# Sending tokens to their experts by gathers from a token table instead of scatters and a read back

## The chip, the cores and the metric

The kernel runs on one core of a Trainium2 chip. The metric is device time in microseconds, the median of several runs. A core has five engines with an instruction queue each: TensorE (PE in the views, its weight loads PEld), VectorE (DVE), ScalarE (ACT), GpSimd (POOL) and SyncE (SP, which here only issues DMAs). They wait for each other through semaphores, and DMAs raise semaphores when their data has landed.

## The reference

One decoder layer on `x` (32 x 56 tokens of 128 numbers, 1792 tokens): self-attention, cross-attention against 32 x 1500 context rows, and a mixture of eight experts, each part added to its input and normalised. The change lies in the experts:

```python
logits = xf @ w_router + b_router
gates = softmax(logits)
topv, topi = top_k(gates, 2)                  # two experts a token
cap = int(1.25 * n / e)                       # 280 slots an expert
onehot = one_hot(topi.reshape(-1), e)
pos = cumsum(onehot)[..., e_flat] - 1         # a token's place with its expert
keep = pos < cap
buf = zeros((e, cap, d)).at[e_flat, posc].add(where(keep, xf[tok], 0))
h = gelu(einsum('ecd,edf->ecf', buf, w1) + b1)
out = einsum('ecf,efd->ecd', h, w2) + b2
y = sum over the two experts of a token, weighted by gate where kept
```

## The kernel before

Three functions follow each other, each a block in which the five engines run their own programs. `self_attention` and `cross_attention` take the first 993 us of the profiled execution. `mix_and_experts` takes the rest, and the change is in it. Tokens lie in 16 tiles of 112 rows (NT, TP); the 8 x 280 = 2240 slots of the experts lie in 20 tiles of 112 rows (NQ). A product on fp32 data shows in the trace as two instructions, so a block of four products is a group of x8.

Up to the slots: the attention output is mixed and normalised into `x2` (L1530). TensorE turns `x2` and multiplies it by the router (L1379, L1385); VectorE finds the two best experts of each token and, with two products that count the tokens ahead (L1390, L1391), a slot number for each token and choice, as floats in `rowf` (L1572) and as integers in `row` (L1573). A slot beyond an expert's capacity gets a number out of range, and the DMA leaves that row out.

Dispatch: ScalarE has copied `x2` twice into `xs` and put behind each row the place `dest` to which its result is to go back (L1461, L1462). GpSimd issues 32 indirect DMAs, one for each tile and choice, that write the 112 rows of `xs` to `queue` in DRAM at their slots (L1326). When all 32 have landed (`sent`), SyncE reads `queue` back into `xb` by five DMAs of four slot tiles each (L1302). TensorE turns these (L1397) into five PSUM banks, ScalarE copies them to `xbT` (L1465), and TensorE waits for all five copies (L1401).

Experts: for each expert e, `hidden(e)` is four products of 280 columns (L1408), ScalarE's Gelu follows each (L1472), and `outcome(e)` is four accumulating products (L1416) into one of two PSUM banks, which VectorE copies out to `obT` (L1590). TensorE's order is hidden(0), hidden(1), outcome(0), hidden(2), outcome(1) and so on; between them it turns finished slot tiles back into rows, two tiles at a time (L1437), VectorE copies these to `xb` (L1595), and GpSimd scatters each tile to its places in `made` (L1335), 20 indirect DMAs.

End: when all 20 have landed (`placed`), SyncE loads `made` into `picked` (L1306), VectorE and ScalarE weight, add and normalise in four groups, and SyncE stores the result (L1311).

No scheduler is at work: each engine's order is the order of the code.

Of the kernel before, what the change touches and what calls it, by code (L numbers as in the profile page):

```python
# [21 lines left out]
F32 = mybir.dt.float32  # L22
F32R = mybir.dt.float32r
U32 = mybir.dt.uint32
# [10 lines left out]
N = B * T  # L35
# [18 lines left out]
FAR = 2 * SLOTS  # L54
FT = F // 128
# [20 lines left out]
          ("dest", TOPK * NT)]  # L76
# [1137 lines left out]
def mix_and_experts(nc, psum, wt, ct, x1, o_dram, queue, made, ins, out):  # L1214

    w1, b1, w2, b2 = ins
    queue_rows = queue.rearrange("(j p) d -> p j d", p=TP)
# [6 lines left out]
    with ExitStack() as ctx:  # L1224
# [17 lines left out]
        row = k.sb("c_row", [TP, TOPK, NT], U32)  # L1242
        back = k.sb("c_back", [TP, NQ], U32)
        wk = k.sb("c_wk", [TP, TOPK, NT])
# [5 lines left out]
        xb = k.sb("c_xb", [TP, NQ, D + 1])  # L1250
# [6 lines left out]
        xs = o[0:TP].rearrange("p b c t -> p (b c t)")[:, 0:TOPK * NT * (D + 1)]\  # L1257
                    .rearrange("p (n t d) -> p n t d", n=TOPK, t=NT)
        y = att

# [9 lines left out]
        e_in, e_out, sel_made, p_made, rows_made = (  # L1270
            k.sem("c_e_in"), k.sem("c_e_out"), k.sem("c_sel"), k.sem("c_p_made"), k.sem("c_rows"))
        cleared, zeroed, sent = k.sem("c_cleared"), k.sem("c_zeroed"), k.sem("c_sent")
# [5 lines left out]
        placed, xs_made, back_made, shifted = (k.sem("c_placed"), k.sem("c_xs_made"), k.sem("c_back_made"),  # L1278
                                               k.sem("c_shifted"))
# [5 lines left out]
        @block.sync  # L1285
        def _(sp):
            for n in range(4):
                sp.dma_start(o[:, 4 * n:4 * n + 4].rearrange("p b c t -> p b (c t)"),
                             o_dram[4 * n:4 * n + 4].rearrange("b p c s t -> p b (c s t)")).then_inc(got_o[n], 16)

            sp.wait_ge(cleared, 1)
            sp.dma_start(queue_rows, xb[:]).then_inc(zeroed, 16)

            for n in range(TOPK):
                sp.dma_start(made_rows[:, n], xb[:, 0:NT, 0:D]).then_inc(zeroed, 16)
# [16 lines left out]
            sp.wait_ge(zeroed, 16 * (1 + TOPK))  # L1312
            sp.wait_ge(stored, 64)

        @block.gpsimd
        def _(pool):

            pool.wait_ge(cT_made, 4)
            pool.tensor_tensor(gated[:], gated[:], x1[:], ALU.subtract).then_inc(less_made, 1)

            pool.wait_ge(rows_made, 1)
            pool.wait_ge(xs_made, 3)
            pool.wait_ge(zeroed, 16 * (1 + TOPK))
            for t in range(NT):
                for n in range(TOPK):
                    pool.indirect_dma_start(  # L1326
                        out=queue, out_offset=bass.IndirectOffsetOnAxis(ap=row[:, n, t:t + 1], axis=0),
                        in_=xs[:, n, t, :], in_offset=None, bounds_check=SLOTS - 1, oob_is_err=False)\
                        .then_inc(sent, 16)

            for n in range(NQ // 2):
                pool.wait_ge(back_made, n // 2 + 1)
                pool.wait_ge(zT_out, n + 1)
                for j in range(2 * n, 2 * n + 2):
                    pool.indirect_dma_start(  # L1335
                        out=made, out_offset=bass.IndirectOffsetOnAxis(ap=back[:, j:j + 1], axis=0),
                        in_=xb[:, j, 0:D], in_offset=None, bounds_check=TOPK * N - 1, oob_is_err=False)\
                        .then_inc(placed, 16)

# [19 lines left out]
        def _(pe):  # L1359
# [34 lines left out]
            for j in range(NQ):  # L1394
                if j % 4 == 0:
                    pe.wait_ge(queued[j // 4], 16)
                mm = pe.transpose(psum[:, 3 + j // 4, (j % 4) * TP:(j % 4 + 1) * TP], xb[:, j, 0:D], ident[0:TP, 0:TP])  # L1397
                if j % 4 == 3:
                    mm.then_inc(bT_made, 1)
            pe.wait_ge(got_f, 64)  # L1400
            pe.wait_ge(bT_out, NQ // 4)  # L1401

            def hidden(e):
                for f in range(FT):
                    if e >= 1:

                        pe.wait_ge(h_out, FT * (e - 1) + f + 1)
                    pe.matmul(psum[:, f, 0:CAP], w1s[:, e, f * 128:(f + 1) * 128], xbT[:, e * CAP:(e + 1) * CAP],  # L1408
                              start=True, stop=True).then_inc(h_made, 1)

            def outcome(e):
                if e >= 2:
                    pe.wait_ge(z_out, e - 1)
                for f in range(FT):
                    pe.wait_ge(h_out, FT * e + f + 1)
                    mm = pe.matmul(psum[:, 4 + e % 2, 0:CAP], w2s[:, e, f, :], hid[:, e % 2, f, :],  # L1416
                                   start=(f == 0), stop=(f == FT - 1))
                mm.then_inc(z_made, 1)

            turned = 0  # L1420
            for e in range(E + 1):
                if e < E:
                    hidden(e)
                if e >= 1:
                    outcome(e - 1)

                whole = e - 1 if e < E else E
                if e == E:
                    pe.wait_ge(z_out, E)
                elif whole > 0:  # L1430
                    pe.wait_ge(z_out, whole)
                while whole > 0 and turned < NQ and (turned + 2) * TP <= whole * CAP:
                    n = turned // 2
                    if n >= 2:
                        pe.wait_ge(zT_out, n - 1)
                    for j in range(2):
                        mm = pe.transpose(psum[0:TP, 6 + n % 2, j * D:(j + 1) * D],  # L1437
                                          obT[:, (turned + j) * TP:(turned + j + 1) * TP], ident)
                    mm.then_inc(zT_made, 1)
                    turned += 2  # L1440

        @block.scalar
        def _(act):
# [16 lines left out]
            for n in range(TOPK):  # L1460
                act.copy(xs[:, n, :, 0:D], x2[:]).then_inc(xs_made, 1)  # L1461
            act.copy(xs[:, :, :, D], C("dest")[0:TP].rearrange("p (n t) -> p n t", n=TOPK)).then_inc(xs_made, 1)  # L1462
            for n in range(NQ // 4):
                act.wait_ge(bT_made, n + 1)
                act.copy(xbT[:, n * SEG:(n + 1) * SEG], psum[:, 3 + n, 0:SEG]).then_inc(bT_out, 1)  # L1465
            act.wait_ge(got_f, 64)
            for e in range(E):
                for f in range(FT):
# [30 lines left out]
        def _(dve):  # L1499
            own = Own(dve, own_v)  # L1500
            own.mark(dve.memset(xb[:], 0.0))
            own.settle()
            dve.memset(xb[:, :, D], float(2 * TOPK * N)).then_inc(cleared, 1)
# [69 lines left out]
            dve.tensor_copy(row[:], rowf[:]).then_inc(rows_made, 1)  # L1573
# [14 lines left out]
            def expert_out(e):  # L1588
                dve.wait_ge(z_made, e + 1)
                dve.tensor_scalar(obT[:, e * CAP:(e + 1) * CAP], psum[:, 4 + e % 2, 0:CAP], b2s[:, e:e + 1], None,  # L1590
                                  ALU.add).then_inc(z_out, 1)

            def rows_out(n):
                dve.wait_ge(zT_made, n + 1)
                dve.tensor_copy(xb[:, 2 * n:2 * n + 2, 0:D],  # L1595
# [3 lines left out]
            for n in range(NQ // 4):  # L1599
                dve.wait_ge(queued[n], 16)  # L1600
                dve.tensor_copy(back[:, 4 * n:4 * n + 4], xb[:, 4 * n:4 * n + 4, D]).then_inc(back_made, 1)
            dve.wait_ge(bT_made, NQ // 4)
# [39 lines left out]
def decoder_layer(nc, x_rows, x_cols, ctx_in, wpack, cpack, rope, hats, nodes, w1, b1, w2, b2, out):  # L1642
# [3 lines left out]
    queue = nc.dram_tensor("queue", [SLOTS, D + 1], F32, kind="Internal").ap()  # L1646
    made = nc.dram_tensor("made", [TOPK * N, D], F32, kind="Internal").ap()
    with ExitStack() as ctx:
# [18 lines left out]
        mix_and_experts(nc, psum, wt, ct, x1, o_dram, queue, made, (w1, b1, w2, b2), out)  # L1667
# [27 lines left out]
def constants():  # L1695
# [26 lines left out]
    put("dest", np.arange(TP)[:, None] + TP * np.arange(TOPK * NT)[None, :])  # L1722
# [59 lines left out]
```

## Time and profile before

| | |
|---|---|
| median of 3 runs | 1176.86 us (1171.98 to 1177.06) |
| the profiled execution, its own time | 1178.07 us |
| its span, first to last instruction | 1176.3 us |
| TensorE busy, share of the span | 83% |
| VectorE, ScalarE, GpSimd busy | 68%, 65%, 66% |
| mean granted TensorE clock | 0.910 of full speed |

All engines are well used over the span as a whole, but these shares are means over stages: in the last 120 us most of them stand idle most of the time. The chain that ended last, the engines' timelines in that stretch and tables by stage tell what a change there is worth. Times in the rows count from the start of the span.

### The profile page before, as it was taken

The numbers are of one execution on the slowest core, as the hardware profiler recorded it, in microseconds if no ns is written. First come the engines' busy times: TensorE is split into PE (matmuls) and PEld (weight loads), VectorE is DVE, ScalarE is ACT, GpSimd is POOL, SyncE is SP. The second block draws the span as 40 slices with busy tenths as digits, with TensorE's granted clock in tenths as the row PEclk, the third lists the DMA queues.
The fourth block names the chain that finished last, engine by engine and source line by source line (L and its number), as shares of the span: only waits on it lengthen the run. The fifth ranks groups of instructions, "written<-read, shape, count | busy, mean of one in ns | idle before, by whom it ended". The sixth has DMA issues, their size and how long they took to land. (4 is left out here: it accounts for less than half of the span.)

```text
span 1176.3 us, 32140 instructions
## 1 busy us (share of the span) xinstructions
PE 972.0 (83%) x11004; PEld 707.0 (60%) x11004; DVE 801.3 (68%) x1919; ACT 764.8 (65%) x1272; POOL 772.8 (66%) x686
## 2 busy tenths in 40 slices
PE   6985479999999999999999999999999996630580
PEld 4544246677777776777776677777777774530360
DVE  6554387888888888788888878888888650660024
ACT  5543247778888877888887778878877764220334
POOL 6532387888877878888787888878888740107250
PEclk8786599999999999999999999999999999955695
DMA  6101545676666666666666666666666663901214
GB/s 212 55 17 35 105 109 148 164 185 180 169 177 170 165 159 180 174 175 177 166 169 157 177 173 181 173 166 171 158 170 159 152 164 120 310 1 37 42 32 101
DMA packets 85960, 168.54 MB, mean 143 GB/s; under 512 B 25706, under 2 KB 49690, under 8 KB 85400
## 3 DMA queue, kind: packets, MB, share of 16 engines
q1 hardware_dynamic: 83672, 164.67, 53.9%
q0 software_dynamic: 1664, 2.31, 0.7%
q10 hardware_dynamic: 576, 0.92, 0.2%
q8 instruction: 30, 0.49, 0.2%
q14 instruction: 18, 0.15, 0.0%
HBM read 80.50 MB, written 13.95 MB: 80 GB/s over the span
## 5 line engine op out<-in xcount | busy, mean ns | idle before, releaser
L1112 DVE TENSOR_REDUCE b_mx<-psum 128x1 f32<-128x500 f32 x672 | 427.3, 671 | 121.7 <-PE psum L1017 114.9
L1072 ACT ACTIVATE b_prob<-psum 125x896 f32<-125x896 f32 x384 | 352.1, 918 | 112.6 <-PE psum L967 111.8
L1017 PE MATMUL psum<-b_khi,b_qmax 128*128 128x500 f32 x672 | 246.6, 420 | 37.2 <-DVE b_mx L1112 31.1
L967 PE MATMUL psum<-b_qstack,b_stack 123*125 123x224 f32 x1536 | 261.0, 292 | 5.1 <-ACT b_prob L1072 1.5
L967 PEld LDWEIGHTS psum<-b_qstack,b_stack 123*125 123x125 f32 x1536 | 199.5, 188 | 45.5 <-issue 36.5
L1179 POOL TENSOR_TENSOR b_kt<-b_kt,tab 128x500 f32<-128x500 f32 x96 | 120.4, 1254 | 120.0 <-DVE b_kt L1120 120.0
L950 PEld LDWEIGHTS psum<-b_prob,cross_vx 125*32 125x32 f32 x6144 | 141.1, 110 | 86.8 <-issue 80.1
L950 PE MATMUL psum<-b_prob,cross_vx 125*32 125x112 f32 x6144 | 188.4, 263 | 1.5 <-ACT b_o L1055 0.9
L200 ACT ACTIVATE xin<-xin,ctx_shift,ctx_rstd 125x128 f32<-125x128 f32 x384 | 170.1, 488 | 28.5 <-POOL ctx_shift L192 28.5
L1172 POOL TENSOR_TENSOR b_qstack<-b_qs,ct 96x896 fp32r<-96x896 f32 x96 | 159.8, 1679 | 0.0
L1017 PEld LDWEIGHTS psum<-b_khi,b_qmax 128*128 128x128 f32 x672 | 112.5, 192 | 72.5 <-DVE b_mx L1112 67.3
L1187 POOL TENSOR_TENSOR b_klo<-b_kt,b_khi 128x500 fp32r<-128x500 f32 x96 | 121.6, 1267 | 28.0 <-ACT b_khi L1063 27.8
L1182 POOL TENSOR_TENSOR b_kt<-b_kt 128x500 f32<-128x500 f32 x96 | 120.3, 1253 | 7.5
L993 PE MATMUL psum<-b_xT,wt 128*128 128x500 f32 x192 | 108.6, 648 | 7.4 <-ACT b_xT L1091 4.4
L1005 PEld LDWEIGHTS psum<-wt,b_xT 128*125 128x125 f32 x768 | 99.2, 189 | 8.9 <-DVE b_kt L1120 1.4
L1005 PE MATMUL psum<-wt,b_xT 128*125 128x128 f32 x768 | 100.2, 274 | 0.9 <-DVE b_kt L1120 0.9
L1127 DVE BATCH_NORM_STATS2 ctx_stats<-xin 125x6 f32<-125x128 f32 x372 | 87.7, 277 | 10.8 <-PEq L216 5.7
L1119 DVE TENSOR_TENSOR b_kt<-psum,tab 128x500 f32<-128x500 f32 x96 | 64.6, 673 | 38.4 <-PE psum L993 38.4
L1091 ACT ACTIVATE b_xT<-psum,wt 128x500 f32<-128x500 f32 x96 | 73.6, 766 | 24.5 <-PE psum L980 24.5
L1081 ACT COPY cross_vx<-psum 125x512 f32<-125x512 f32 x96 | 56.8, 592 | 44.1 <-PE psum L1005 44.1
L192 POOL TENSOR_TENSOR ctx_rstd<-ctx_scaled,whole 125x12 f32<-125x12 f32 x32 | 73.0, 2281 | 2.5
L1120 DVE STREAM_SHUFFLE b_kt<-psum 128x500 f32<-128x500 f32 x96 | 69.2, 721 | 0.0
(190 smaller groups left out, 987.7 us busy)
## 6 DMA issues: line engine op xcount, KB each, us to landing
b_stack<-b_khi SPq DMA_DIRECT2D x256, 187.5 KB, 3.1
b_qstack<-bias_nodes SPq DMA_DIRECT2D x384, 91.0 KB
xin<-ctx_in SPq DMA_DIRECT2D x96, 256.0 KB, 3.5
b_stack<-b_klo SPq DMA_DIRECT2D x128, 187.5 KB, 3.5
c_w<-w SPq DMA_DIRECT2D x2, 2048.0 KB, 11.9
o_sums<-b_o SPq DMA_DIRECT2D x16, 224.0 KB, 3.0
c_o<-o_sums SPq DMA_DIRECT2D x4, 896.0 KB, 7.8
b_qs<-xq_split SPq DMA_DIRECT2D x96, 28.0 KB, 1.9
```

The lines of the kernel that those rows point to most:

```text
L200: act.activation(x, x, ACT.Identity, bias=at["shift"][:, c:c + 1], scale=at["rstd"][:, c:c + 1])\
L950: mm = pe.matmul(psum[32 * j:32 * j + 32, BV, half * OC:(half + 1) * OC], vx[:, n % 2, c, VH * VW * g:VH * VW * g + 32], prob[:, c % 4, OC ...
L967: mm = pe.matmul(psum[0:CH, 2 * (c % 2) + g // 2, GC * (g % 2):GC * (g % 2 + 1)], stack[0:97 + 2 * HAT, n % 2, g, c * CH:(c + 1) * CH], qs ...
L993: pe.matmul(psum[:, BX, 0:KB], W("xk"), xT[:, n % 2, r * KB:(r + 1) * KB], start=True, stop=True).then_inc(k_made, 1)
L1005: mm = pe.matmul(psum[0:CH, BX, c * D:(c + 1) * D], xT[:, n % 2, at:at + CH], W("xv"), start=True, stop=True)
L1017: pe.matmul(psum[:, BK + (seq(0, n) * NU + j) % 2, 0:KB], qmax[:, n % 2, :, :].rearrange("p h q -> p (h q)")[:, 128 * m:128 * (m + 1)], kh ...
L1072: act.activation(prob[:, c % 4, :].rearrange("p (a c) -> p a c", a=2), psum[0:CH, 2 * (c % 2):2 * (c % 2) + 2, 0:HALF], ACT.Exp).then_inc( ...
L1112: dve.tensor_reduce(mx[:, m, r:r + 1], psum[:, BK + (seq(0, n) * NU + j) % 2, 0:KB], AX.X, ALU.max)\
L1172: pool.tensor_tensor(qstack[0:96, n % 2, j, :, :].rearrange("p g (h q) -> p g h q", h=GH), strided(qs[:, n % 2, :, :], [[T, NG], [0, GH], ...
L1179: pool.tensor_tensor(t[:, 1, :], t[:, 1, :], tab[:, 1, r * KB:(r + 1) * KB], ALU.mult)\
L1182: pool.tensor_tensor(t[:, 0, :], t[:, 0, :], t[:, 1, :], ALU.add).then_inc(k_sum, 1)
L1187: pool.tensor_tensor(klo[:, n % 2, cols], kt[:, r, 0, :], khi[:, n % 2, cols].bitcast(F32), ALU.subtract).then_inc(k_split, 1)
```

## The change

The direction is turned round: instead of writing each token to its slot, the kernel finds for each slot the token that belongs there and fetches it.

For each of the 32 tiles-and-choices q, VectorE works out in which slot tile each of its 112 tokens falls (`reached`, `block_of`, `inside`) and at which row of that tile (`within`). `hot[:, q]` is a 112 x 112 one-hot matrix in bf16 (token by row of a slot tile), `parts[:, q]` holds for each token its number plus one, split into a high and a low part so that bf16 holds both exactly, in the column of its slot tile. 32 accumulating products on TensorE give for each slot the two parts of the place `dest`, zero where the slot is empty. VectorE makes of them `back` (where the result goes) and `pick` (which token to fetch; out of range for an empty slot, which keeps the zeros of `xb`). SyncE has stored `x2` as a table `tokens` in DRAM. GpSimd issues 20 gathers, one for each slot tile, straight into `xb`.

The waits change too: the groups of four slot tiles are turned one at a time through one PSUM bank between the experts' products, and expert e waits only for the groups that hold its slots. `outcome` has one bank instead of two. `queue`, `xs`, their clearing and copies, and the read back are gone; the constants pack has 165 more columns.

```diff
-            sp.dma_start(queue_rows, xb[:]).then_inc(zeroed, 16)
...
-            sp.wait_ge(sent, 16 * TOPK * NT)
-            for n in range(NQ // 4):
-                sp.dma_start(xb[:, 4 * n:4 * n + 4, :], queue_rows[:, 4 * n:4 * n + 4, :]).then_inc(queued[n], 16)
+            sp.wait_ge(x2_made, NT)
+            for n in range(4):
+                sp.dma_start(token_rows[:, 4 * n:4 * n + 4, :], x2[:, 4 * n:4 * n + 4, :]).then_inc(kept, 16)
...
-            pool.wait_ge(rows_made, 1)
-            pool.wait_ge(xs_made, 3)
-            pool.wait_ge(zeroed, 16 * (1 + TOPK))
-            for t in range(NT):
-                for n in range(TOPK):
-                    pool.indirect_dma_start(
-                        out=queue, out_offset=bass.IndirectOffsetOnAxis(ap=row[:, n, t:t + 1], axis=0),
-                        in_=xs[:, n, t, :], in_offset=None, bounds_check=SLOTS - 1, oob_is_err=False)\
-                        .then_inc(sent, 16)
+            pool.wait_ge(index_made, 1)
+            pool.wait_ge(kept, 64)
+            pool.wait_ge(zeroed, 16 * TOPK)
+            for j in range(NQ):
+                pool.indirect_dma_start(
+                    out=xb[:, j, :], out_offset=None, in_=tokens,
+                    in_offset=bass.IndirectOffsetOnAxis(ap=pick[:, j:j + 1], axis=0), bounds_check=N - 1,
+                    oob_is_err=False).then_inc(queued[j // 4], 16)
...
+        GROUPS = [-(-(e + 1) * CAP // (4 * TP)) for e in range(E)]
...
+            for q in range(TOPK * NT):
+                if q % 8 == 0:
+                    pe.wait_ge(hot_made, q // 8 + 1)
+                mm = pe.matmul(psum[0:TP, 3, 0:2 * NQ], hot[:, q, :], parts[:, q, :], start=(q == 0),
+                               stop=(q == TOPK * NT - 1))
+            mm.then_inc(found_made, 1)
             pe.wait_ge(got_f, 64)
-            pe.wait_ge(bT_out, NQ // 4)
+
+            def turn_in(n):
+                pe.wait_ge(queued[n], 64)
+                positive(pe, bT_out, n)
+                for i in range(4):
+                    mm = pe.transpose(psum[:, 5, i * TP:(i + 1) * TP], xb[:, 4 * n + i, :], ident[0:TP, 0:TP])
+                mm.then_inc(bT_made, 1)
...
             def outcome(e):
-                if e >= 2:
-                    pe.wait_ge(z_out, e - 1)
+                positive(pe, z_out, e)
...
-                    mm = pe.matmul(psum[:, 4 + e % 2, 0:CAP], w2s[:, e, f, :], hid[:, e % 2, f, :],
+                    mm = pe.matmul(psum[:, 4, 0:CAP], w2s[:, e, f, :], hid[:, e % 2, f, :],
...
+                    while brought < GROUPS[e]:
+                        turn_in(brought)
+                        brought += 1
                     hidden(e)
+                    if e + 1 < E and brought < GROUPS[e + 1]:
+                        turn_in(brought)
+                        brought += 1
...
-            for n in range(TOPK):
-                act.copy(xs[:, n, :, 0:D], x2[:]).then_inc(xs_made, 1)
...
+            for q in range(0, Q, 8):
+                dve.tensor_tensor(hot[:, q:q + 8, :], strided(C("within")[0:TP], [[0, 8], [1, TP]]),
+                                  strided(within[:, q:q + 8], [[1, 8], [0, TP]]), ALU.is_equal).then_inc(hot_made, 1)
+            dve.wait_ge(found_made, 1)
```

TensorE's instructions from the counting products (L1390, L1391; L1399, L1400 after) to the third expert stand before like this, the transposes of all 20 slot tiles ahead of the first `hidden` (`c_xbT` as input):

```order
L1391 MATMUL psum<-c_rt,ct 112x128
L1397 MATMUL psum<-ct,c_xb 128x112 x20
L1408 MATMUL psum<-c_xbT,c_w 128x280 x8
L1416 MATMUL psum<-c_hid,c_w 128x280 x4
L1408 MATMUL psum<-c_xbT,c_w 128x280 x4
L1416 MATMUL psum<-c_hid,c_w 128x280 x4
```

And after:

```order
L1400 MATMUL psum<-c_rt,ct 112x128
L1406 MATMUL psum<-c_parts,c_hot 112x40 x32
L1415 MATMUL psum<-ct,c_xb 128x112 x4
L1426 MATMUL psum<-c_xbT,c_w 128x280 x4
L1415 MATMUL psum<-ct,c_xb 128x112 x4
L1426 MATMUL psum<-c_xbT,c_w 128x280 x4
L1433 MATMUL psum<-c_hid,c_w 128x280 x4
L1426 MATMUL psum<-c_xbT,c_w 128x280 x4
L1415 MATMUL psum<-ct,c_xb 128x112 x4
L1433 MATMUL psum<-c_hid,c_w 128x280 x4
```

The 32 one-hot products have come in ahead, and the 20 transposes have moved apart: four ahead of hidden(0), four between hidden(0) and hidden(1), four behind hidden(2), and so on.

On VectorE, behind the slot numbers (`c_rowf`), before: one cast, and then the gate weights.

```order
L1572 TENSOR_REDUCE c_rowf<-c_rt 112x32
L1573 CAST c_row<-c_rowf 112x32
L1575 SCALAR_TENSOR_TENSOR c_rt<-c_rt 112x128
L1578 TENSOR_TENSOR c_rt<-c_rt 112x128 x2
L1580 TENSOR_REDUCE c_wk<-c_rt 112x32
```

And after (`c_o` is the memory in which `reached` and `inside` lie):

```order
L1592 TENSOR_REDUCE c_rowf<-c_rt 112x32
L1595 TENSOR_TENSOR c_o<-c_rowf,ct 112x672
L1597 TENSOR_REDUCE c_block_of<-c_o 112x32
L1598 TENSOR_TENSOR c_o<-c_o 112x640
L1599 SCALAR_TENSOR_TENSOR c_within<-c_block_of,c_rowf 112x32
L1602 TENSOR_TENSOR c_parts<-c_o,ct 112x32x20 x2
L1606 TENSOR_TENSOR c_hot<-ct,c_within 112x896 x4
L1609 COPY c_found<-psum 112x40
L1610 SCALAR_TENSOR_TENSOR c_found<-c_found 112x20
L1612 TENSOR_SCALAR c_found<-c_found 112x20
L1613 SCALAR_TENSOR_TENSOR c_found<-c_found 112x20
L1615 TENSOR_SCALAR c_found<-c_found 112x20
```

The gate weights (L1575 and on) have moved behind the last cast, and 18 instructions stand where the one cast stood (behind these rows come one more step on `c_found`, L1616, and the casts to `back` and `pick`, L1617 and L1618).

## Rows read from the trace of the kernel before

**Rows 1.** Chain that ended last, in order of time: start us, us, what.
```profile
1025.01 2.30 DVE c_gated L1528
...
1037.31 1.32 PE psum L1385 x8
...
1055.70 0.43 DVE c_rowf L1572
...
1096.18 2.06 DMA queue<-c_o,c_row
...
1099.69 5.03 DMA c_xb<-queue
1104.77 1.77 PE psum L1397 x8
1106.56 0.54 ACT c_xbT L1465
1107.24 5.66 PE psum L1408 x16
...
1114.79 1.89 PE psum L1408 x8
...
1118.56 0.22 PE psum L1437 x2
...
1149.44 2.30 DMA made<-c_xb,c_back
```

**Rows 2.** GpSimd's timeline: start, us, instruction, [idle before and what ended it].
```profile
1057.27 1.15 POOL L1326 DMA_INDIRECT queue<-c_o,c_row  x1 [36.17 <-DVE c_row L1573]
1058.72 0.94 POOL L1326 DMA_INDIRECT queue<-c_o,c_row  x1 [0.30 <-issue]
...
1121.55 0.94 POOL L1335 DMA_INDIRECT made<-c_xb,c_back  x1 [0.31 <-issue]
```

**Rows 3.** By stretch: length, busy us of each engine (count), PEclk, DMA share, GB/s.
```profile
1056.30:1098.20 41.90, 0.00 (x0) 0.00 (x0) 1.93 (x9) 0.00 (x0) 30.42 (x32) 0.50 0.10 28
...
1107.20:1138.80 31.60, 31.56 (x134) 25.20 (x135) 5.06 (x13) 16.29 (x33) 10.66 (x12) 0.95 0.07 20
```

**Rows 4.** TensorE's timeline, the last expert's second block.
```profile
1138.80 2.05 PE L1416 MATMUL psum<-c_hid,c_w 128*128 128x280 f32 x8
```

**Rows 5.** VectorE's timeline: reductions, small linked steps, copy out, 512 columns.
```profile
1055.70 0.42 DVE L1572 TENSOR_REDUCE c_rowf<-c_rt 112x32 f32<-112x256 f32 x1
1056.15 0.18 DVE L1573 CAST c_row<-c_rowf 112x32 uint32<-112x32 f32 x1
...
1057.54 0.17 DVE L1581 TENSOR_TENSOR c_col<-c_wk 112x16 f32<-112x16 f32 x1
1057.75 0.17 DVE L1582 TENSOR_SCALAR c_col<-c_col 112x16 f32<-112x16 f32 x1
...
1138.79 0.51 DVE L1590 TENSOR_SCALAR c_obT<-psum,c_b 128x280 f32<-128x280 f32 x1 [3.15 <-PE psum L1416]
...
1157.16 0.69 DVE L1628 TENSOR_TENSOR c_att<-c_att,c_o 112x512 f32<-112x512 f32 x1 [0.30 <-ACT c_o L1484]
```

**Rows 6.** TensorE by stretch: length, busy us (count), granted clock, DMA share, GB/s.
```profile
1036.00:1038.00 2.00, 2.00 (x13) 0.50 0.04 8
...
1110.00:1111.00 1.00, 1.00 (x4) 0.71 0.00 0
1111.00:1112.00 1.00, 1.00 (x6) 1.00 0.00 0
```

**Rows 7.** DMA issues: what, queue, kind, count, KB each, median us to landing.
```profile
c_o<-made SPq DMA_DIRECT2D x8, 224.0 KB, 4.6
queue<-c_xb SPq DMA_DIRECT2D x1, 1128.8 KB, 15.6
...
ct<-cpack SPq DMA_DIRECT2D x1, 306.0 KB, 4.0
```

**Rows 8.** ScalarE's timeline, the copies to `xs`.
```profile
1043.51 3.68 ACT L1461 COPY c_o<-c_x 112x2048 f32<-112x2048 f32 x2
```

More of the change, by code:

```diff
@@ L54 @@
 FAR = 2 * SLOTS
+PART = 64
+NOWHERE = 4 * N
 FT = F // 128
@@ L75 @@
           ("cosa", HD), ("sina", HD), ("before", TP), ("ones", TP), ("iota", E), ("slot", E),
-          ("dest", TOPK * NT)]
+          ("edge", NQ + 1), ("within", TP), ("high", TOPK * NT), ("low", TOPK * NT)]
 def columns(cols):
@@ L1211, in _, with mix_and_experts @@
             periods(pool, period)
-def mix_and_experts(nc, psum, wt, ct, x1, o_dram, queue, made, ins, out):
+def mix_and_experts(nc, psum, wt, ct, x1, o_dram, tokens, made, ins, out):
     w1, b1, w2, b2 = ins
-    queue_rows = queue.rearrange("(j p) d -> p j d", p=TP)
+    token_rows = tokens.rearrange("(t p) d -> p t d", p=TP)
     made_rows = made.rearrange("(n t p) d -> p n t d", n=TOPK, p=TP)
@@ L1241, in mix_and_experts @@
         rowf = k.sb("c_rowf", [TP, TOPK, NT])
-        row = k.sb("c_row", [TP, TOPK, NT], U32)
+        block_of = k.sb("c_block_of", [TP, TOPK * NT])
+        within = k.sb("c_within", [TP, TOPK * NT])
+        parts = k.sb("c_parts", [TP, TOPK * NT, 2 * NQ], BF16)
+        hot = k.sb("c_hot", [TP, TOPK * NT, TP], BF16)
+        found = k.sb("c_found", [TP, 6, NQ])
         back = k.sb("c_back", [TP, NQ], U32)
+        pick = k.sb("c_pick", [TP, NQ], U32)
         wk = k.sb("c_wk", [TP, TOPK, NT])
@@ L1392, in _ @@
               .then_inc(p_made, 1)
[L1394 to L1399, printed above, removed]
-            pe.wait_ge(got_f, 64)
-            pe.wait_ge(bT_out, NQ // 4)
+            for q in range(TOPK * NT):
[4 more added lines that the diff above has]
+            mm.then_inc(found_made, 1)
+            pe.wait_ge(got_f, 64)
+            def turn_in(n):
[4 more added lines that the diff above has]
+                mm.then_inc(bT_made, 1)
             def hidden(e):
+                pe.wait_ge(bT_out, GROUPS[e])
                 for f in range(FT):
+                    if e == 0 and f == 3:
+                        pe.wait_ge(index_made, 1)
                     if e >= 1:
@@ L1458, in _ @@
             act.activation(rt[:, 1, :, :], rt[:, 0, :, :], ACT.Exp).then_inc(e_out, 1)
-            for n in range(TOPK):
-                act.copy(xs[:, n, :, 0:D], x2[:]).then_inc(xs_made, 1)
[L1462 to L1465, printed above, removed]
             act.wait_ge(got_f, 64)
+            brought = 0
             for e in range(E):
+                while brought < GROUPS[e]:
+                    act.wait_ge(bT_made, brought + 1)
+                    act.copy(xbT[:, brought * SEG:(brought + 1) * SEG], psum[:, 5, 0:SEG]).then_inc(bT_out, 1)
+                    brought += 1
                 for f in range(FT):
@@ L1500, in _ @@
             own = Own(dve, own_v)
-            own.mark(dve.memset(xb[:], 0.0))
-            own.settle()
-            dve.memset(xb[:, :, D], float(2 * TOPK * N)).then_inc(cleared, 1)
+            dve.memset(xb[:], 0.0).then_inc(cleared, 1)
             for t in range(NT):
@@ L1572, in _ @@
             own.link(dve.tensor_reduce(rowf[:], rt[:, 2:4, :, :], AX.X, ALU.add))
-            dve.tensor_copy(row[:], rowf[:]).then_inc(rows_made, 1)
+            Q = TOPK * NT
+            slot = rowf[:].rearrange("p n t -> p (n t)")
+            own.link(dve.tensor_tensor(reached, strided(slot, [[1, Q], [0, NQ + 1]]),
+                                       strided(C("edge")[0:TP], [[0, Q], [1, NQ + 1]]), ALU.is_ge))
+            own.mark(dve.tensor_reduce(block_of[:], reached[:, :, 1:NQ], AX.X, ALU.add))
@@ new lines, in _ @@
+            own.link(dve.tensor_tensor(inside, reached[:, :, 0:NQ], reached[:, :, 1:NQ + 1], ALU.subtract))
+            own.mark(dve.scalar_tensor_tensor(out=within[:], in0=block_of[:], scalar=-float(TP), in1=slot,
+                                              op0=ALU.mult, op1=ALU.add))
+            for m, name in enumerate(("high", "low")):
+                own.mark(dve.tensor_tensor(parts[:, :, m * NQ:(m + 1) * NQ], inside,
+                                           strided(C(name)[0:TP], [[1, Q], [0, NQ]]), ALU.mult))
@@ new lines, in _ @@
+            own.settle()
+            for q in range(0, Q, 8):
+                dve.tensor_tensor(hot[:, q:q + 8, :], strided(C("within")[0:TP], [[0, 8], [1, TP]]),
+                                  strided(within[:, q:q + 8], [[1, 8], [0, TP]]), ALU.is_equal).then_inc(hot_made, 1)
+            dve.wait_ge(found_made, 1)
+            own.link(dve.tensor_copy(found[:, 0:2, :], psum[0:TP, 3, 0:2 * NQ].rearrange("p (m j) -> p m j", m=2)))
+            own.link(dve.scalar_tensor_tensor(out=found[:, 2, :], in0=found[:, 0, :], scalar=float(PART),
+                                              in1=found[:, 1, :], op0=ALU.mult, op1=ALU.add))
@@ new lines, in _ @@
+            own.link(dve.tensor_scalar(found[:, 3, :], found[:, 2, :], 0.0, float(NOWHERE), ALU.is_equal, ALU.mult))
+            own.link(dve.scalar_tensor_tensor(out=found[:, 4, :], in0=found[:, 2, :], scalar=-1.0, in1=found[:, 3, :],
+                                              op0=ALU.add, op1=ALU.add))
+            own.link(dve.tensor_scalar(found[:, 5, :], found[:, 4, :], float(N), -float(N), ALU.is_ge, ALU.mult))
+            own.link(dve.tensor_tensor(found[:, 5, :], found[:, 5, :], found[:, 4, :], ALU.add))
@@ L1575, in _ @@
+            own.link(dve.tensor_copy(back[:], found[:, 4, :]))
+            dve.tensor_copy(pick[:], found[:, 5, :]).then_inc(index_made, 1)
             own.link(dve.scalar_tensor_tensor(out=rt[:, 4, :, :], in0=rt[:, 4, :, :], scalar=float(CAP),
@@ L1594, in rows_out @@
                 dve.wait_ge(zT_made, n + 1)
-                dve.tensor_copy(xb[:, 2 * n:2 * n + 2, 0:D],
+                dve.wait_ge(bT_made, (2 * n + 1) // 4 + 1)
+                dve.tensor_copy(xb[:, 2 * n:2 * n + 2, :],
                                 psum[0:TP, 6 + n % 2, 0:2 * D].rearrange("p (t d) -> p t d", t=2)).then_inc(zT_out, 1)
[L1599 to L1602, printed above, removed]
             done = 0
@@ L1645, in decoder_layer @@
     o_dram = nc.dram_tensor("o_sums", [NT, 128, 2 * VH, 2, T], F32, kind="Internal").ap()
-    queue = nc.dram_tensor("queue", [SLOTS, D + 1], F32, kind="Internal").ap()
+    tokens = nc.dram_tensor("tokens", [N, D], F32, kind="Internal").ap()
     made = nc.dram_tensor("made", [TOPK * N, D], F32, kind="Internal").ap()
@@ L1666, in decoder_layer @@
         cross_attention(nc, psum, wt, ct, xq_split, (hat_dram, node_dram), o_dram, start, ctx_in)
-        mix_and_experts(nc, psum, wt, ct, x1, o_dram, queue, made, (w1, b1, w2, b2), out)
+        mix_and_experts(nc, psum, wt, ct, x1, o_dram, tokens, made, (w1, b1, w2, b2), out)
 def resize_weights(n_in, n_out):
@@ L1720, in constants @@
     put("slot", np.tile(np.arange(E) * CAP, (128, 1)))
-    put("dest", np.arange(TP)[:, None] + TP * np.arange(TOPK * NT)[None, :])
+    dest = 1 + np.arange(TP)[:, None] + TP * np.arange(TOPK * NT)[None, :]
+    put("high", dest // PART)
+    put("low", dest % PART)
+    put("edge", np.tile(TP * np.arange(NQ + 1), (128, 1)))
+    put("within", np.tile(np.arange(TP), (128, 1)))
     ck, sk, _ = rotary(S, HD)
```

31 lines of the change are left out of this document (17 added, 14 removed).

## The prediction

> **What bounds the kernel now.** I read the chain that ended last first, in order of time, then each engine's own timeline over the same stretch. The first 1056 us (two attentions, mixing, the router's scores) contain nothing that the change touches on the chain, so the whole argument lies in the last 120 us. The reader is to see four stages there [rows 1]. The slot numbers are ready as floats at 1056.13 and as integers at 1056.33 (the cast at 1056.15 lasts 0.18). Then the chain is GpSimd alone: 32 scatters from 1057.27, one every 1.25 us, of which 0.94 us is busy and 0.30 the gap behind it [rows 2]; only the first took 1.15. While that goes on TensorE does nothing and its granted clock stands at 0.50, the lower of its two levels (1.2 GHz) [rows 3]. The last scatter begins at 1096.18, lands 2.06 us later, the queue comes back by 5.03 us of DMA, and the first expert's product starts at 1107.24 [rows 1]. From the index to the first product is thus 1107.24 − 1056.33 = 50.91 us. The third stage is TensorE: 31.60 us with 31.56 busy [rows 3], 1.89 us for each block of four products (eight instructions) and eight experts of two blocks [rows 1]. The fourth is the end: GpSimd's last scatters to `made` trail the last expert, whose second block begins at 1138.80 [rows 4], and the last one lands at 1149.44 + 2.30 = 1151.74 [rows 1]. That is 12.94 us after the block began.
>
> **What the change does to these stages.** I follow four moments: index, first product (h0), last expert's second block (o7), last landing.
>
> *Index.* VectorE gets 18 instructions between the float slots and the two integer lists, where there was one cast. Its price per column comes from two tensor operations of different width: 512 columns 0.69 us, 2048 columns 2.30 us [rows 1, 5], so 1.05 ns a column. That gives 0.86 for 672 columns, 0.82 for 640 and 1.09 for 896. A reduction over 256 columns took 0.42, so over 608 it costs 0.42 + 352 x 1.05 ns = 0.79; small linked operations start 0.21 apart [rows 5]. Up to the first one-hot tile: 0.86 + 0.79 + 0.82 + 0.19 + 2 x 0.82 + 1.09 = 5.4 us, 5.3 with the overlap of unlinked neighbours. Then 32 one-hot products run on TensorE against the other three tiles on VectorE. No bf16 product of 112 weight columns and 40 moving columns is in the trace. The nearest is the router's: 8 moving columns, 1.32 us for 8 instructions at the same low clock, 0.165 us each; from above I take the transposes of 112 columns, 1.77 us for 8, 0.22 each [rows 1]; from below, VectorE's tiles: the last ends 3 x 1.04 = 3.1 us after the first, and 8 products behind it, if each cost half a router's, add 0.7. So 3.8 to 7.1 us, and I take 32 x 0.165 = 5.3, TensorE being a little behind VectorE. Eight small operations on the found numbers follow: 8 x 0.21 = 1.7, and 0.1 for the signal. Index at 1056.12 + 5.3 + 5.3 + 0.1 + 1.7 = 1068.5 (1067.0 to 1070.3), 12.2 us later than now.
>
> The Trainium skill's page "TensorE: Matmul & The Clock Gate" (LDWEIGHTS) prices a weight load at its columns over 1.2 GHz, 93 ns for 112. By that VectorE's tiles would set this stage and the index would come an estimated 1.4 us sooner; the router's row stands against it.
>
> *First product.* A gather of 112 rows of 512 bytes is not in the trace. The nearest rows are the 52 indirect scatters: 112 rows each, and the first 32 with 129 columns go at the same 1.25 us as the 20 with 128 [rows 2]. I take 1.25. A lower end would be the 0.94 without the gap; no indirect row is dearer than 1.15 + 0.30, so dearer prices are rivals below. The first follows the index by 0.94 us, as now (1057.27 − 1056.33). The fourth begins 0.94 + 1.45 + 2 x 1.25 = 4.9 us after the index and lands 2.06 later, at 6.95. Four transposes at the low clock take 0.88, the copy with its two signals 0.10 + 0.54 + 0.14 [rows 1]. So h0 comes 8.6 us behind the index, at 1077.1, where it was 1107.24: **30.1 us earlier**. The wait for all five groups is gone, and with it the read back.
>
> *Experts.* Groups land every 5.0 us, at 6.95, 11.95, 16.95, 21.95 and 26.95 behind the index. Expert e needs (e+1) x 280 slots, so groups 1, 2, 2, 3, 4, 4, 5, 5. Two blocks and transposes cost about 4.3 us per expert against 3.1 us of gathers (20 x 1.25 / 8), so after the second group TensorE is the slower and is the bound again. Walking the new order: h0 at the low clock 8.6 to 12.4; the second group's transposes and copy to 14.0; h1 to 15.9, then o0, h2 to 19.7, where the third group has been there since 16.95; the fourth is wanted at 24.1 and the fifth at 32.6, 2 and 5.6 us after they land. Three things make this stretch longer than now. First, h0 and h1 together took 5.66 us [rows 1], with the rise of the clock at about 1110.6 in them [rows 6]; now 3.78 + 0.88 + 0.7 + 1.89 = 7.25, so +1.6. Second, the transposes of groups 3 to 5 stand between the blocks, 3 x 0.44 = +1.3 (two at full clock take 0.22 [rows 1]). Third, `outcome` has one PSUM bank where it had two: for e up to 6 the copy out (0.51 us [rows 5]) lies behind the next `hidden` of 1.89, but the last has none, +0.6. From h0 to o7 31.56 + 3.5 = 35.1 us.
>
> *End.* GpSimd is free of gathers 26 us behind the index; the first scatter to `made` could start at 22, and at 1.25 against TensorE's pace the queue has caught up by the third pair (30). So the end hangs on the last expert as now: 12.94. Landing at 1077.1 + 35.1 + 12.9 = 1125.1 instead of 1151.74.
>
> *At nothing.* The token table (four DMAs from `x2` once it is made, near 1037) must be there at 1068; a load of the same 224 KB takes 4.6 us to land [rows 7]. ScalarE's copies to `xs` were not waited for: 3.68 us that end 9 us before the slots [rows 8]. The DMA that clears `queue` (1128.8 KB [rows 7]) ran under the mixing stage. The 165 more columns of `ct` are 84 KB on a load of 306 KB that takes 4.0 us [rows 7], an estimate of at most 0.3 us at the start. The change removes 12 indirect DMAs (15 us of GpSimd), which is in the sum already.
>
> **Sum.** 50.91 − 12.2 − 8.6 = 30.1 gained to h0, 3.5 given back: **26.6 us**. The profiled execution took 1178.07, so 1151.5 by its own time. That one is 1.2 above the median of 1176.86, so I predict 1150.3. Differences under 0.5% (6 us) I count as no change, about what a measurement of this kernel can tell.
>
> **Rivals.**
> A, gathers dearer: at 2.0 us each GpSimd is the bound, its last gather is issued 41 us behind the index, 20 scatters take 25 more and land 2.3 later: 1068.5 + 68.4 = 1136.9, 1163 in all. For it: no row shows a gather. Against: scatter prices do not move with width.
> B, other side: GpSimd holds every gather until its rows have landed, 1.25 + 2.06 = 3.3 us each. Then 0.9 + 66 + 25 + 2.3 = 94 us behind the index, 1162.7, 11 us later than now: 1189, slower. It decides from 2.75 us per gather (0.9 + 55 + 25 + 2.3 = 83.2 = 1151.7 − 1068.5). Against: the scatters follow each other at 1.25 while each takes 2.06 to land.
> C, the clock stays low: TensorE takes transposes, waits for a copy, and starts blocks in pieces. Router and mixed transposes kept it busy from 1036 to 1038 at 0.50 without a rise; dense products from 1107.2 raised it at 1110.6 [rows 6]. If it never rose, 15 more blocks at 3.78 instead of 1.89 (28 us) and the transposes put the end some 31 us later: 1182. Against: after 8.6 there is always a dense block running. One late rise costs 2 us and is in my range.
> The same page (HAM oscillation) tells of a kernel whose products came in bursts between DMA waits and began every burst at the low clock; that is C by rule. By the trace the clock rose after one dense stretch, and here the waits end with the second group.
>
> **Chances.** My forecast (1143 to 1158, from index 1067 to 1070, clock rise 2 us either way, runs 5 us apart) 0.80; A and prices between 0.09; C 0.04; B 0.03; better than 1143 0.04 (gathers near 0.94, cheap one-hots). For 8 in 10 with room for part of A I give 1143 to 1162. Faster 0.93, same 0.04 (C, within 0.5%), slower 0.03 (B).
>
> **What would show it.** Gathers 1.25 apart; first gather near 1069.4; h0 near 1077; TensorE without waits for DMA from the third group on; clock at full from h1; last scatter landed near 1125 and 24.6 us after it unchanged. I am wrong if the gathers stand more than 1.5 apart, if one-hots take over 8 us, or if TensorE's blocks take 3.8 us past 1083.

## The result and the profile after

| | before | after |
|---|---|---|
| median | 1176.96 us of 4 runs (1171.98 to 1178.83) | 1150.6 us of 4 runs (1148.77 to 1152.32) |
| ratio to before, 95% interval | | 0.9757 [0.9729, 0.9784] |
| profiled execution: span | 1176.3 us | 1147.0 us |
| mean granted TensorE clock | 0.910 | 0.924 |

The forecast was 1150.3 in a range of 1143 to 1162. The two profiled spans differ by 29.3 us, of which 1.4 lie ahead of the change (the slot numbers are ready at 1056.13 and 1054.71); that part of the program is the same, and over the profiles of this study it ended anywhere from 1050.8 to 1060.5. So from here on I count from the moment when the float slot numbers are ready ("slots") to the end of the span: 120.2 us before, 92.3 after, 27.9 less.

The chain of the changed kernel from the slots to the first expert, in order of time (start us, us, what):

```profile
1054.28 0.43 DVE c_rowf L1592
...
1058.87 4.11 DVE c_hot L1606 x4
...
1063.03 0.95 PE psum L1406 x8
...
1065.51 0.19 DVE c_pick L1618
...
1070.73 2.59 DMA c_xb<-tokens,c_pick
...
1073.46 0.99 PE psum L1415 x4
...
1074.54 0.54 ACT c_xbT L1488
...
1075.12 3.79 PE psum L1426 x8
```

The new work on VectorE ends at 1065.70 with `c_pick`, 10.99 us behind the slots. In it the four one-hot tiles take 4.11 without a gap, and TensorE adds only 0.95 for the last eight products: VectorE leads here and TensorE keeps up. The fourth gather starts at 1070.73 and lands 2.59 later, and the first expert's product starts at 1075.12, 20.4 behind the slots. Before it was 51.1 (1107.24 − 1056.13, [rows 1]).

GpSimd's timeline (start, us, instruction, idle before and what ended it), the first two gathers, the last, the first scatters, and the last:

```profile
1066.62 1.22 POOL L1334 DMA_INDIRECT c_xb<-tokens,c_pick  x1 [46.94 <-DVE c_pick L1618]
1068.14 0.99 POOL L1334 DMA_INDIRECT c_xb<-tokens,c_pick  x1 [0.30 <-issue]
...
1091.40 0.99 POOL L1334 DMA_INDIRECT c_xb<-tokens,c_pick  x1 [0.30 <-issue]
1092.69 0.98 POOL L1342 DMA_INDIRECT made<-c_xb,c_back  x1 [0.30 <-issue]
...
1102.58 0.94 POOL L1342 DMA_INDIRECT made<-c_xb,c_back  x1 [2.21 <-DVE c_xb L1641]
...
1120.38 0.94 POOL L1342 DMA_INDIRECT made<-c_xb,c_back  x1 [0.31 <-issue]
```

A gather costs 0.99 + 0.30 = 1.29 us against the scatter's 0.94 + 0.30 [rows 2]. At 1102.58 GpSimd has waited 2.21 us for VectorE's copy, so by then it has caught up with TensorE. The last scatter lands 2.26 after 1120.38, at 1122.64.

TensorE's timeline (start, us, instruction, idle before and what ended it) from the first expert, and its last block:

```profile
1075.12 3.78 PE L1426 MATMUL psum<-c_xbT,c_w 128*128 128x280 f32 x8 [0.68 <-ACT c_xbT L1488]
1078.74 0.55 PE L1415 MATMUL psum<-ct,c_xb 112*128 112x112 f32 x4
1079.91 2.15 PE L1426 MATMUL psum<-c_xbT,c_w 128*128 128x280 f32 x8 [0.62 <-ACT c_xbT L1488]
1081.90 2.05 PE L1433 MATMUL psum<-c_hid,c_w 128*128 128x280 f32 x8
...
1109.72 2.15 PE L1433 MATMUL psum<-c_hid,c_w 128*128 128x280 f32 x8 [0.38 <-DVE c_obT L1635]
```

After the first group's transposes no wait for a gather stands in TensorE's rows; there are two for the copy of a group (0.68 and 0.62) and one (0.38), ahead of the last block, for the emptying of the single PSUM bank. From the first product to the last block it is 34.6 us where it was 31.56 [rows 1, 4], and from there to the last landing 12.92 where it was 12.94.

### The profile page after: what moved, and what is told of

Read it like the earlier page. It is cut to its first block and busy times, and to the rows that moved or that the text cites. A ratio compares the mean times of both kernels' runs of the same rounds, so it can differ in the third digit from the quotient of the medians.

```text
span 1147.0 us, 32197 instructions
## 1 busy us (share of the span) xinstructions
PE 971.0 (85%) x11036; PEld 708.2 (62%) x11036; DVE 809.6 (71%) x1930; ACT 760.3 (66%) x1269; POOL 762.2 (66%) x674
## 5 line engine op out<-in xcount | busy, mean ns | idle before, releaser
L1184 POOL TENSOR_TENSOR b_kt<-b_kt 128x500 f32<-128x500 f32 x96 | 120.2, 1252 | 7.5
L1122 DVE STREAM_SHUFFLE b_kt<-psum 128x500 f32<-128x500 f32 x96 | 69.1, 720 | 0.0
```

Of the source, the lines that this page charges most:

```text
L1184: pool.tensor_tensor(t[:, 0, :], t[:, 0, :], t[:, 1, :], ALU.add).then_inc(k_sum, 1)
```

## The experiments

The variants are compared by four moments, in us behind the slots; each row is one profile, the ratio is that of the timed runs to the kernel before. The two variants that leave rows out are told under 3.

| | first product | last block | last landing | end | ratio, 95% interval |
|---|---|---|---|---|---|
| before | 51.1 | 82.7 | 95.6 | 120.2 | |
| changed | 20.4 | 55.0 | 67.9 | 92.3 | 0.9757 [0.9729, 0.9784] |
| changed, again | 20.4 | 57.5 | 70.4 | 95.0 | 0.9779 [0.9747, 0.9811] |
| all groups first | 40.9 | 73.0 | 85.9 | 110.4 | 0.9905 [0.9871, 0.9939] |
| four more gathers, late | 20.4 | 55.7 | 69.1 | 93.8 | 0.9788 [0.9745, 0.9832] |
| four more gathers, ahead | 25.5 | 60.4 | 73.3 | 98.1 | 0.9815 [0.9782, 0.9847] |
| warm (11 products) | 19.9 | 56.5 | 69.4 | 94.4 | 0.9768 [0.9737, 0.9799] |
| a group per expert | 18.7 | 55.8 | 68.7 | 93.1 | 0.9772 [0.9741, 0.9802] |
| both, and a bank | 18.4 | 52.7 | 65.2 | 90.1 | 0.9748 [0.9714, 0.9782] |
| the same, 14 products | 19.2 | 52.0 | 64.6 | 89.1 | 0.9720 [0.9692, 0.9747] |

**1. All groups first.** Is the gain that of running the experts under the gathers, or that of the DMAs that are gone?

```diff
-        GROUPS = [-(-(e + 1) * CAP // (4 * TP)) for e in range(E)]
+        GROUPS = [NQ // 4 for e in range(E)]
```

> The changed kernel, but TensorE turns all five groups of slot tiles, and ScalarE copies them, before the first expert's product, as the kernel before did. I compare the stretch from the float slot numbers to the end of the span: 120.2 us in the profile of before, 92.3 in that of the changed kernel. Theory (most of the gain is that the experts run under the gathers): the last gather lands 39.3 us behind the slots, transposes and copy add 1.7, so the first product is at 41.0 instead of 20.4; from there 31.6 + 0.6 to the last block, 12.9 to the last landing, 24.4 to the end: 110.5, 18 more, and about 1169 us in all. Rival (the gain is that of 12 indirect DMAs and the read back less, and TensorE's work would have to be waited for anyway): at most 3 more, 92 to 95.

Measured: 110.4 from the slots to the end, first product at 40.9. TensorE's timeline of this variant, the first transposes and the last group's:

```profile
1078.36 1.01 PE L1415 MATMUL psum<-ct,c_xb 112*128 112x112 f32 x4 [4.11 <-DMA c_xb<-tokens,c_pick]
...
1093.82 1.01 PE L1415 MATMUL psum<-ct,c_xb 112*128 112x112 f32 x4 [4.12 <-DMA c_xb<-tokens,c_pick]
1095.45 5.64 PE L1426 MATMUL psum<-c_xbT,c_w 128*128 128x280 f32 x16 [0.62 <-ACT c_xbT L1488]
```

TensorE takes 1.0 us per group and waits 4.1 for the next; the first two `hidden` take 5.64, as before (5.66, [rows 1]). The rival falls: of the 27.9 us, 18.1 are the overlap and 9.8 the rest (an index 10.8 us later, and a way from the index to the first product that is 21.0 shorter: 29.9 us instead of 50.9). Against the second profile of the changed kernel the overlap is worth 15.4 of 25.1. The timed runs agree that it is the larger part: the intervals of the two ratios lie well apart (0.9871 to 0.9939, and 0.9729 to 0.9811 for the changed kernel's two sets together).

**2. Four more gathers, late and ahead.** The same four idle gathers (into memory that nobody reads) in front of the fifth group, and in front of the first.

```diff
             for j in range(NQ):
+                if j == NQ - 4:
+                    for i in range(4):
+                        pool.indirect_dma_start(
+                            out=spare[:, i, :], out_offset=None, in_=tokens,
...
                 pool.indirect_dma_start(
```

> The changed kernel with four more gathers on GpSimd ahead of the fifth group, into memory that nobody reads; 5.2 us more work for GpSimd. Theory (TensorE bounds from the second group on, GpSimd has slack): the fifth group lands at 44.5 behind the slots where TensorE wants it at 43.8, 0.8 us of wait, and the scatters at the end catch up but for about 1 us: 93 to 94 us from the slots to the end instead of 92.3. Rival (the 40 indirect DMAs in a row on GpSimd are the bound): 5.2 more, 97.5.

> The same four idle gathers as in the variant with four more gathers ahead of the fifth group (which cost about 1 us there), but put ahead of the first group. Theory (a DMA on GpSimd is on the chain up to the first group and off it after that): the first product comes 5.2 us later, 25.6 behind the slot numbers instead of 20.4, and so does everything else: 97.5 us from the slots to the end, up to 2.7 more where the clock rises late, as it did in the second profile of the changed kernel (95.0 instead of 92.3). Rival (the gathers' order doesn't matter, GpSimd's total does): as there, 93.8 to 96.5.

Measured: late, 93.8, of which 1.2 over the changed kernel at the last landing; ahead, the first product 5.1 later and 98.1 at the end, 5.8 over it. In the late variant TensorE's only wait for a gather behind the first group is the fifth group's, and GpSimd never waits again (TensorE's timeline, then GpSimd's at the place where it waited 2.21 before):

```profile
1102.76 0.60 PE L1424 MATMUL psum<-ct,c_xb 112*128 112x112 f32 x4 [0.35 <-DMA c_xb<-tokens,c_pick]
```

```profile
1110.27 0.94 POOL L1351 DMA_INDIRECT made<-c_xb,c_back  x1 [0.31 <-issue]
1111.52 0.94 POOL L1351 DMA_INDIRECT made<-c_xb,c_back  x1 [0.30 <-issue]
```

So a gather's 1.29 us count in full ahead of the first group and not behind it, until GpSimd's slack is used up. That slack is about 4 us: the last scatter starts 1.2 later for 5.2 us of gathers, and in the changed kernel GpSimd's waits for VectorE's copies add up to 4.0 beyond the usual gap of 0.30. The timed runs alone don't separate the two variants (their intervals overlap); this rests on one profile of each.

**3. What a gather's price depends on.** Two variants leave out rows by the bound of the gathers; the slots concerned stay zero, so the experts work on other numbers.

```diff
-                    in_offset=bass.IndirectOffsetOnAxis(ap=pick[:, j:j + 1], axis=0), bounds_check=N - 1,
+                    in_offset=bass.IndirectOffsetOnAxis(ap=pick[:, j:j + 1], axis=0), bounds_check=15,
```

> The changed kernel with a bound on the gathers that leaves out every token from number 896 on, so that about half of the rows of each gather are listed but not moved (those slots stay zero and the result changes). Theory (GpSimd's price goes with the 112 rows listed): gathers stay 1.29 us apart, only the time from the start of a gather to its landing (2.59) may fall a little; slots to end 92.3 within 0.5. Rival (the price goes with the rows moved): about 1.0 apart or less, and the fourth gather lands a us earlier.

> The changed kernel with a bound that leaves out every token from number 16 on, so that each gather lists 112 rows and moves next to none (the experts then work on zeros and the result changes). Theory (GpSimd's price goes with the rows listed): gathers still 1.29 us apart; start to landing shorter than 2.5, near 2.0; slots to end within 1 us of the changed kernel's 92.3 to 95.0 but for what the clock does. Rival (the price goes with the rows moved): 0.3 to 0.6 apart, first group landed 2 to 3 us earlier.

The first, with a bound of 895, left out less than meant: GpSimd's queue moved 2.04 MB instead of 2.30, 0.26 less of the gathers' 1.15. (Slots are given out in the order of the tokens, and an expert has 280 for 1792 x 2 / 8 = 448 on average, so most slots hold early tokens.) Its gathers stood 1.29 apart and landed in 2.54, and it took 93.1 from the slots to the end, 0.8 more than the 92.3 and outside the 0.5 expected; 0.7 of it lies between the first product and the end of the second `hidden` (the first block ran 4.10 us instead of 3.78). The second moved 1.17 MB, next to nothing but the scatters. GpSimd's timeline and the chain of the second:

```profile
1064.20 0.99 POOL L1334 DMA_INDIRECT c_xb<-tokens,c_pick  x1 [0.30 <-issue]
1065.50 0.99 POOL L1334 DMA_INDIRECT c_xb<-tokens,c_pick  x1 [0.30 <-issue]
```

```profile
1066.79 2.11 DMA c_xb<-tokens,c_pick
```

The price on GpSimd is the same 1.29 whether 112 rows move or next to none; only the landing falls, for the fourth gather from 2.59 to 2.11 and in the median of the twenty from 2.5 to 2.1. From the slots to the end it took 92.3. That fits the 32 scatters that moved only the rows with a slot and cost as much each as 20 that move nearly all. Every one of these DMAs lists 112 rows; what one that lists fewer would cost is not shown.

**4. The clock at the start.** The second profile of the changed kernel, run for comparison, differed from the first by 2.7 us, and 2.5 of it lie in one place, the first two blocks; the other 0.3 come behind the last landing.

> The changed kernel once more, on the same chip as the three variants of it that run beside it, so that they are compared with it and not only with the kernel before. From the float slot numbers to the end of the span 92.3 us, as in its first profile; about 1150.6 in all.

By stretch (length; busy us and count of PE, PEld, DVE, ACT, POOL; granted clock; DMA share; GB/s): the first and the second `hidden` and the stretch from there to the last block, in the first profile and then in the second.

```profile
1075.10:1078.70 3.60, 3.58 (x8) 2.67 (x9) 0.00 (x0) 2.63 (x4) 2.69 (x4) 0.53 0.17 44
1079.90:1082.00 2.10, 2.09 (x9) 1.73 (x10) 0.00 (x0) 1.31 (x3) 1.79 (x2) 1.00 0.21 55
1082.00:1109.70 27.70, 27.34 (x131) 21.89 (x129) 5.59 (x14) 13.31 (x29) 19.25 (x21) 1.00 0.15 42
```

```profile
1077.30:1081.40 4.10, 4.05 (x9) 2.90 (x10) 0.00 (x0) 2.77 (x4) 3.19 (x4) 0.50 0.22 54
1082.80:1086.70 3.90, 3.88 (x9) 2.93 (x10) 0.00 (x0) 1.48 (x3) 2.99 (x4) 0.52 0.19 44
1086.70:1114.40 27.70, 27.35 (x131) 21.85 (x129) 5.57 (x14) 13.22 (x28) 17.43 (x19) 1.00 0.14 38
```

In the first profile the clock rose (from 1.2 to 2.4 GHz) at the end of the first block, in the second only at the end of the second, with the same work ahead of it. Four variants try to take this out. The first adds 11 products on TensorE whose results nobody reads ("warm"), the second makes a group of three or two slot tiles for each expert, the third joins both, gives the last expert's second block a PSUM bank of its own and turns back a pair of finished tiles ahead of that block's copy, and the fourth is the third with 14 products instead of 11:

```diff
             pe.wait_ge(got_f, 64)
+            for i in range(WARM):
+                pe.matmul(psum[:, 6, 0:CAP], w2s[:, 0, 0, :], w1s[:, 0, 0:CAP], start=True, stop=True)
```

> The changed kernel with 11 more products of 280 columns on TensorE, whose results nobody reads, between the last one-hot product and the first group's landing, where TensorE otherwise waits 9.5 us; they should bring the clock up before the first expert. Theory (the second group's landing, 23.8 us behind the slots, is what holds the second block, and the low clock of the first hides in that wait): 92.1, 0.2 less than the changed kernel. Rival (the term of my prediction: the first block at the low clock costs 1.6 us and more): 90.1, 2.2 less.

```diff
+        ENDS = [0] + [-(-(e + 1) * CAP // TP) for e in range(E)]
+        GROUPS = [e + 1 for e in range(E)]
+        group = lambda j: next(n for n in range(E) if j < ENDS[n + 1])
...
-                pe.wait_ge(queued[n], 64)
+                pe.wait_ge(queued[n], 16 * (ENDS[n + 1] - ENDS[n]))
```

> The changed kernel with eight groups of 3, 2, 3, 2, 3, 2, 3 and 2 slot tiles instead of five of 4, each just what the next expert needs. Theory (the start of TensorE's stretch is set by the landing of the tiles, group by group): three tiles land 1.3 us before four, the second expert needs five tiles and not eight, so the second block starts about 1.5 us earlier and the rest follows: 90.8 from the slots to the end. Rival (TensorE's own work sets the pace from the first landing, and the smaller groups only add waits): 92.3 or more.

```diff
-                positive(pe, z_out, e)
+                positive(pe, z_out, e if e < E - 1 else 0)
...
-                    mm = pe.matmul(psum[:, 4, 0:CAP], w2s[:, e, f, :], hid[:, e % 2, f, :],
+                    mm = pe.matmul(psum[:, 4 + e // (E - 1), 0:CAP], w2s[:, e, f, :], hid[:, e % 2, f, :],
```

> The eight groups, the 11 clock-raising products, the last expert's second block in a PSUM bank of its own, and one pair of finished tiles turned back ahead of that block's copy. Theory: with the smaller groups landed early the full clock now counts, 3 us off at the start; the wait of 0.6 us ahead of the last block goes, and some 0.7 at the end: 88.0 from the slots to the end, about 1146.5 in all. Rival (the low clock and the bank cost nothing): as with the eight groups alone, 90.8.

> The version with eight groups, clock-raising products and the bank of its own, with 14 instead of 11 such products: with 11 TensorE stood idle for 2.6 us before the first block, the clock fell at its start, and the block ran 3.84 us. Theory: 14 products end about when the first tiles land, the clock stays up, the first block takes 1.9 to 2.2 us, and 1 to 1.5 us go at the start: 88.5 to 89.2 from the slots to the end instead of 90.1. Rival (the second and third groups' landings hold TensorE anyway): 90.1. The median against the kernel before 0.970 to 0.975 either way.

The warm variant missed both numbers (94.4). TensorE's timeline of it:

```profile
1065.49 8.24 PE L1412 MATMUL psum<-c_w 128*128 128x280 f32 x22
1075.01 0.60 PE L1418 MATMUL psum<-ct,c_xb 112*128 112x112 f32 x4 [1.27 <-DMA c_xb<-tokens,c_pick]
1076.29 2.15 PE L1429 MATMUL psum<-c_xbT,c_w 128*128 128x280 f32 x8 [0.68 <-ACT c_xbT L1491]
1080.21 0.60 PE L1418 MATMUL psum<-ct,c_xb 112*128 112x112 f32 x4 [1.77 <-DMA c_xb<-tokens,c_pick]
1081.44 3.81 PE L1429 MATMUL psum<-c_xbT,c_w 128*128 128x280 f32 x8 [0.62 <-ACT c_xbT L1491]
```

Half of the theory holds: the first block is fast (2.15), and then TensorE waits for the second group, which it has 23.8 behind the slots as expected. But behind that wait (1.77), the group's transposes (0.60) and the wait for their copy (0.62) the clock fell again, as the second block began (length; PE busy; granted clock; DMA share; GB/s):

```profile
1080.00:1081.00 1.00, 0.60 (x4) 1.00 0.25 57
1081.00:1082.00 1.00, 0.56 (x1) 0.71 0.08 22
1082.00:1083.00 1.00, 1.00 (x4) 0.50 0.15 36
```

That block took 3.81. The smaller groups brought the first product to 18.7 and the second block to 23.6 (25.2 in the changed kernel's first profile), and both blocks ran at the low clock, 4.10 each: 93.1, where 90.8 was expected. In the third variant the first block ran 3.84, behind 1.49 of waiting for the tiles, 0.51 of transposes and 0.58 of waiting for the copy (2.6 in all, of which TensorE was idle for 2.1): 90.1 instead of 88.0. With 14 it came as expected:

```profile
1068.15 9.25 PE L1414 MATMUL psum<-c_w 128*128 128x280 f32 x28
1077.24 0.45 PE L1420 MATMUL psum<-ct,c_xb 112*128 112x112 f32 x3
1078.27 2.15 PE L1431 MATMUL psum<-c_xbT,c_w 128*128 128x280 f32 x8 [0.58 <-ACT c_xbT L1490]
1080.27 0.36 PE L1420 MATMUL psum<-ct,c_xb 112*128 112x112 f32 x2
1081.47 2.15 PE L1431 MATMUL psum<-c_xbT,c_w 128*128 128x280 f32 x8 [0.84 <-ACT c_xbT L1490]
```

The idle products now run into the landing (the first tiles are there some 0.9 us before they end), both blocks are at the full clock, and 89.1 from the slots to the end is the shortest of all. Of the 3.2 us to the first profile of the changed kernel, 2.5 lie ahead of the first expert's second block (the groups and the clock together) and 0.8 between there and the last landing, where the bank and the pair of tiles count; the stretch behind it took 0.2 more. Its median was 1146.54 us, ratio 0.9720 [0.9692, 0.9747]. Its interval ends where that of the changed kernel's five-round run begins (0.9747) and overlaps that of the first (0.9729 to 0.9784), so that it is faster than the changed kernel is likely from the timed runs, and shown only for the stretch, by one profile each. The three other variants of this group can't be told from the changed kernel by their ratios.

## Why the prediction was right

Taken by its own terms:

- **Index.** Forecast 12.4 behind the slots, measured 10.99. VectorE's part was right: 5.3 forecast to the end of the first one-hot tile, about 5.2 measured. The miss is the term "32 x 0.165" for the products. The router's row was the wrong neighbour: its eight instructions are four fp32 products, while a bf16 product of 40 columns took 0.95 / 8 = 0.12 us at the low clock. So VectorE set the pace, not TensorE, and the index came 1.4 us sooner. By the 93 ns that the Trainium skill's page "TensorE: Matmul & The Clock Gate" (LDWEIGHTS) gives for a weight load of 112 columns VectorE sets the pace too; the trace agrees with that, though a product with its load took 0.12 us.
- **First product.** Forecast 8.6 behind the index, measured 9.4. The terms were a little too small: the fourth gather lands in 2.59, not 2.06 (0.53 of the 0.8; the scatters that gave 2.06 wrote to DRAM and moved fewer rows), and the gathers ahead of it, at 1.29 instead of 1.25, and the transposes with their copy added some 0.15 each. Together with the index the forecast of 30.1 us earlier became 30.7.
- **Experts.** Forecast +3.5 against before, measured +3.0 in the first profile and +5.5 in the second. The transposes (3 x 0.39 instead of 0.44) and the bank (0.6) came as said, and from the third group on TensorE waits for no DMA. What is left is the clock: the first three steps up to the end of the second `hidden` took 6.95 and 9.4 us against 7.25. The "one late rise costs 2 us" is what the second profile shows, with 2.5. So "clock at full from h1" held in the first profile and not in the second, where h1 took 3.96 and ran until 29.8 behind the slots (the 1083 of the prediction is 26.9): one block more at the low clock than forecast.
- **End.** 12.94 forecast, 12.92 measured; then 24.4 where it was 24.6.
- **Sum.** 26.6 forecast; 26.4 between the medians, 27.9 and 25.1 in the two profiles from the slots on. Errors of +1.4 (index), −0.8 (first product) and +0.5 or −2.0 (experts) cancel in part, so that the sum is closer than its terms is partly luck. The first profile was taken of the fastest of the four timed runs, with the highest granted clock (0.924, the others 0.917 to 0.921), so its 27.9 lies at the favourable end.

Of the rivals, A (gathers at 2.0 us) is out, as a gather cost only 0.04 more than a scatter, and so is B (GpSimd holds each gather until it has landed), as gathers 1.29 apart take 2.59 to land. C, the low clock throughout, did not come; but the clock did come down again for single blocks behind the waits between groups, in the warm variant (3.81 us for the second block). The Trainium skill's page "TensorE: Matmul & The Clock Gate" (HAM oscillation) tells of bursts that each begin at the low clock behind a DMA wait; the first block of the changed kernel and the second of the warm variant agree with it. The second block of the second profile, also at the low clock, is no such case: ahead of it stood a wait of 0.62 for a copy and none for a DMA. Behind the second block no DMA wait follows, and the clock stays at 1.00 up to the last block.

## What to carry to other kernels

A chain of indirect DMAs on one queue costs by the DMA, here 1.25 to 1.29 us each with 112 rows listed, however few of them move. So the first thing to ask is how many lie ahead of the first consumer: a group there counts in full, a group behind it counts nothing until the queue's slack is gone. Most of this gain (18 of 28 us by the first profile, 15 of 25 by the second) came from letting consumers start on the first group. That the gather is what made this possible is argued from the code and not run: a scatter fills the slots in the order of the tokens, so that no slot tile is known to be complete until all 32 have landed. Price a small product by a row of its own type, not by one that the trace splits in two instructions.

## What the runs showed of the hardware that was not expected

The granted clock of the same kernel rose after one block in one profile and after two in another, which moved the end by 2.5 us. A clock that was up fell again behind waits of 1.8 us for a DMA and 0.6 for a copy, so that warming TensorE kept both first blocks fast only in the variant where no wait behind it was longer than 0.84; each of these is one profile. From start to landing a gather took 2.5 us in the median with all rows and 2.1 with next to none, so most of it has nothing to do with the data.
